# Taking 22 products of zeros out of TensorE's program ahead of its first products on data

## The chip, the cores and the metric

The kernel runs on one core of a Trainium2 chip. The metric is the device time of one execution in microseconds (us). An execution is taken by the hardware profiler as well; its span runs from the first to the last instruction, and a little time lies around it.

## What is computed

One transformer layer in float32 on x of shape (4, 256, 256): a layer norm, then grouped-query attention (4 groups of 4 heads, head size 128, rotary positions, causal) and a gated feed-forward block that keeps the two largest of every four hidden values, both added to x.

```python
xn = _layernorm(x)
q = _rope(einsum('bim,ghmd->bghid', xn, w_aq)); k = _rope(einsum('bim,gmd->bgid', xn, w_ak))
v = einsum('bim,gmd->bgid', xn, w_av)
p = softmax(causal(einsum('bghid,bgjd->bghij', q * m, k * m)))
attn = einsum('bghid,ghdm->bim', einsum('bghij,bgjd->bghid', p, v), w_ao)
h = silu(einsum('bsh,hi->bsi', xn, w_gate)) * einsum('bsh,hi->bsi', xn, w_up)
out = x + attn + einsum('bsi,ih->bsh', _sparsify_2to4(h), w_down)
```

## The kernel before

There is one program per engine (TensorE, VectorE, ScalarE, GpSimd, and SyncE for the transfers). Each runs strictly in the order written out by hand, and the engines meet by semaphores. Each program has `first_batch()` for batch 0, a loop `batch(it)` over batches 1 to 3, and `after_batches()`. Products are split: a value is held as a high part and a low remainder, and `product` (L1003) issues three matmuls (high by high, high by low, low by high).

In batch 0 the weights arrive as 512 KB pieces. For each, ScalarE copies the high part (`split_hi`, L453) and VectorE (L680) or GpSimd (L360, L363) subtracts it to get the low part. These pieces lie in buffers that are used for other things later: the pieces `GATE0_W`, `GATE1_W`, `UP0_W` and `O2_W` lie where `w_down` is loaded, so `load_down` (L303) waits until their low parts are made. SyncE's queue has `load_down` directly ahead of `spread_inverses(0, 0)` (L267), which stores the inverted row sums of the softmax and reads them back spread over all partitions.

TensorE's batch 0 begins with `warm_up(18)` (L1009): it waits for `warm_ready`, given by VectorE's `fill_warm` (L683), and multiplies a bfloat16 tile of zeros, 128 by 128 by 512, 18 times into the bank `acc`, which nobody reads then. `transpose_xn(0)` (L1014) follows as soon as VectorE has normalized the input, then `keys(0)` (L1034, two banks of 12 products) and `queries(0, 0)` (L1040, two banks of 12). Then come `warm_up(4)` and `gate_and_up(0, 0, (0, 1))` (L1057): two members of 12 products each, which need the low parts `wg_lo` (VectorE) and `wu_lo` (GpSimd) and a bank that VectorE has emptied of the queries. `scores(0, 0)` comes behind them.

VectorE's batch 0 fills `warm`, normalizes, splits `wk_lo`, makes `xt_lo` (L727), rotates the keys bank by bank (L737 to L739), splits `wg_lo` (L680), rotates the queries, and so on. GpSimd splits `wo_lo` and `wq_lo`, adds the two parts of the rotated keys (L374), splits `wu_lo` and adds the queries. ScalarE makes the high parts, then `silu` of the first gate member (L524), `kt_hi`, `wg_hi` of `GATE1_W`, the second `silu`, and `wo_hi` of `O2_W`.

Of the kernel before, what the change touches and what calls it, by code (L numbers as in the profile page):

```python
# [12 lines left out]
P = 128  # L13
# [5 lines left out]
def layer_program(nc, x, w_aq, w_ak, w_av, w_ao, w_gate, w_up, w_down, cos, sin, identity, causal, out):  # L19
    B, T, M = x.shape  # L20
    G, H, _, D = w_aq.shape
    I = w_gate.shape[1]
    KC = M // P
# [32 lines left out]
    with ExitStack() as ctx:  # L56
        def sb(name, shape, dt=F32):
            return ctx.enter_context(nc.sbuf_tensor(name, shape, dt))

        def sem(name):  # L60
            return ctx.enter_context(nc.semaphore(name))
# [48 lines left out]
        warm = sb("warm", [P, BANK], BF16)  # L110
# [12 lines left out]
        acc = banks[:, 7, :]  # L123
# [4 lines left out]
        warm_ready = sem("warm_ready")  # L128
# [137 lines left out]
        def _(sp):  # L266
# [20 lines left out]
            def load(k):  # L287
                source, target, _, _, _ = pieces[k]
                if last_in_place(k):
                    piece_split(sp, last_in_place(k)[-1])  # L290
                sp.dma_start(target, source).then_inc(stage_loaded[PLACE_OF[k]], 16)
# [689 lines left out]
        def _(pe):  # L981
# [24 lines left out]
                pe.matmul(out, left_hi, right_lo, start=False, stop=False, skip_group_check=shared)  # L1006
                return pe.matmul(out, left_lo, right_hi, start=False, stop=stop, skip_group_check=shared)  # L1007

            def warm_up(products):  # L1009
                pe.wait_ge(warm_ready, 1)  # L1010
                for _ in range(products):
                    pe.matmul(acc, warm[:, 0:P], warm[:], start=True, stop=True)

            def transpose_xn(it):  # L1014
                if isinstance(it, int):
                    pe.wait_ge(ident_loaded, 16)
                pe.wait_ge(xn_ready, it + 1)
                for c in range(KC):
                    bank_free(it, use_of(it, "transpose_xn") + c)
                    for t in range(TT):  # L1020
                        last = pe.transpose(pj[c][:, t * P:(t + 1) * P], xn[:, t, c * P:(c + 1) * P], ident[:])
                    last.then_inc(pj_full, 1)
# [11 lines left out]
            def keys(it):  # L1034
                wait_count(pe, xt_ready, it, KC, KC)
                if isinstance(it, int):
                    piece_split(pe, K_W)
                project(it, use_of(it, "keys"), lambda c, h: wk_hi[:, c, h], lambda c, h: wk_lo[:, c, h])

            def queries(it, g):  # L1040
                if isinstance(it, int):
                    piece_split(pe, QUERY_W[g])
                project(it, use_of(it, f"queries{g}"), lambda c, h: wq_hi[:, g, c, h], lambda c, h: wq_lo[:, g, c, h])

            def values(it):
                if isinstance(it, int):
                    piece_split(pe, V_W)
                for t in range(TT):
                    bank_free(it, use_of(it, "values") + t)
                    rows = slice(t * P, (t + 1) * P)  # L1050
                    for c in range(KC):
                        last = product(pj[t], xt_hi[:, c, rows], xt_lo[:, c, rows],
                                       wv_hi[:, c].rearrange("p g d -> p (g d)"),
                                       wv_lo[:, c].rearrange("p g d -> p (g d)"), c == 0, c == KC - 1)
                    last.then_inc(pj_full, 1)

            def gate_and_up(it, a, members):  # L1057
                if isinstance(it, int):
                    piece_split(pe, GATE_W[a])
                    piece_split(pe, UP_W[a])  # L1060
                for r in members:
                    bank_free(it, piece_use(it, a, r))
                    for j, (hi, lo) in enumerate(((wg_hi, wg_lo), (wu_hi, wu_lo))):
                        for c in range(KC):
                            last = product(pj[r % 2][:, j * T:(j + 1) * T], hi[:, a, c, r], lo[:, a, c, r],
                                           xt_hi[:, c], xt_lo[:, c], c == 0, c == KC - 1)
                    last.then_inc(pj_full, 1)
# [42 lines left out]
            def transpose_p(it, g, blocks=range(3)):  # L1110
                n = it * G + g

                for j in blocks:
                    p = (p0[:], p1[:, :, 0:P], p1[:, :, P:T])[j]
                    if j < 2:
                        wait_count(pe, o_scaled, n, TT, j + 1 - TT)
                        pe.wait_ge(p_exp, n * TT + j + 1)
                    else:
                        pe.wait_ge(pt_ready, n * 3 + 1)
                    for h in range(H):  # L1120
                        last = pe.transpose(tp[(5 * g + j) % 2][:, h * P:(h + 1) * P], p[:, h], ident[:])  # L1121
                    last.then_inc(tp_full, 1)

            def weigh_values(it, g, tiles=range(TT)):
                n = it * G + g
                heads = slice(g * D, (g + 1) * D)
                pairs = (((0, 0),), ((0, 1), (1, 2)))
                for t in tiles:
                    pe.wait_ge(pt_ready, n * 3 + 2 + t)
                    for k, j in pairs[t]:  # L1130
                        last = product(tp[(5 * g + 3 + t) % 2], v_hi[:, k, heads], v_lo[:, k, heads],
                                       pt_hi[:, j].rearrange("p h q -> p (h q)"),
                                       pt_lo[:, j].rearrange("p h q -> p (h q)"), k == 0, k == t)
                    last.then_inc(o_full, 1)

            def project_heads(it, g, tiles=range(TT)):
                n = it * G + g
                if not isinstance(n, int) or n < G:
                    piece_split(pe, HEADS_W[g])
                if g == 0 and 0 in tiles and not isinstance(n, int):  # L1140
                    pe.wait_ge(out_ready, it)

                for t in tiles:
                    pe.wait_ge(o_ready, n * TT + t + 1)
                    for h in range(H):
                        last = product(acc[:, t * M:(t + 1) * M], ot_hi[:, t, h], ot_lo[:, t, h], wo_hi[:, g, h],
                                       wo_lo[:, g, h], g == 0 and t == 0 and h == 0, g == G - 1 and h == H - 1,
                                       shared=True)
                closing = G - 2 if isinstance(it, int) and it == B - 1 else G - 1
                if g == closing and TT - 1 in tiles:  # L1150
                    last.then_inc(acc_full, 1)
# [12 lines left out]
            def project_down(it, a, tiles=range(TT)):  # L1164
                n = it * A + a + 1
                pe.wait_ge(kept_ready, n)
                pe.wait_ge(wd_loaded, 16)
                for t in tiles:
                    for r in range(R):
                        last = pe.matmul(acc[:, t * M:(t + 1) * M], hid[:, r, t * P:(t + 1) * P], wd[:, a, r],  # L1170
                                         start=False, stop=False, skip_group_check=True)
                if isinstance(n, int) and n == B * A and TT - 1 in tiles:
                    last.then_inc(down_full, 1)

            def first_batch():
                warm_up(18)
                transpose_xn(0)
                keys(0)
                queries(0, 0)
                warm_up(4)  # L1180
                gate_and_up(0, 0, (0, 1))
                scores(0, 0)
                queries(0, 1)
                transpose_p(0, 0, (0, 1))
                values(0)
                scores(0, 1)
                queries(0, 2)
                transpose_p(0, 0, (2,))
                weigh_values(0, 0, (0,))
                gate_and_up(0, 0, (2, 3))  # L1190
                weigh_values(0, 0, (1,))
                scores(0, 2, (0,))
                transpose_p(0, 1, (0,))
                scores(0, 2, (1,))
                transpose_p(0, 1, (1,))
                project_heads(0, 0, (0,))
                queries(0, 3)
                transpose_p(0, 1, (2,))
                weigh_values(0, 1, (0,))
                project_heads(0, 0, (1,))  # L1200
                project_down(0, 0)
                gate_and_up(0, 1, (0, 1))
                gate_and_up(0, 1, (2, 3))
                weigh_values(0, 1, (1,))
# [112 lines left out]
```

## Time and profile before

| | |
|---|---|
| median of 3 runs | 306.49 us (306.25 to 306.49) |
| profiled execution | 306.97 us, span 305.2 us |
| mean granted TensorE clock | 0.994 |
| TensorE matmul busy | 292.0 us, 96% of the span |
| VectorE busy | 246.9 us, 81% |
| ScalarE busy | 206.3 us, 68% |
| GpSimd busy | 147.5 us, 48% |

The busy shares are averages over the span. TensorE's is lower in the first 47 us, while weights arrive, than in the rest; so the first stretch is read from the chain of waits and from the instructions in order of time. A granted clock of 1.00 is 2.4 GHz, one of 0.50 is 1.2 GHz.

### The profile page before, as it was taken

The numbers are of one execution on the slowest core, as the hardware profiler recorded it, in microseconds if no ns is written. First come the engines' busy times: TensorE is split into PE (matmuls) and PEld (weight loads), VectorE is DVE, ScalarE is ACT, GpSimd is POOL, SyncE is SP. The second block draws the span as 40 slices with busy tenths as digits, with TensorE's granted clock in tenths as the row PEclk, the third lists the DMA queues.
The fourth block names the chain that finished last, engine by engine and source line by source line (L and its number), as shares of the span: only waits on it lengthen the run. The fifth ranks groups of instructions, "written<-read, shape, count | busy, mean of one in ns | idle before, by whom it ended". The sixth has DMA issues, their size and how long they took to land.

```text
span 305.2 us, 6126 instructions
## 1 busy us (share of the span) xinstructions
PE 292.0 (96%) x2109; PEld 270.5 (89%) x2109; DVE 246.9 (81%) x459; ACT 206.3 (68%) x484; POOL 147.5 (48%) x115
## 2 busy tenths in 40 slices
PE   8579899999999999999999999999999999999896
PEld 2468788999998999999999999999999999999794
DVE  3899897959979587978979677987988767997945
ACT  3789968869446877568465886668464886848441
POOL 1697998393591536035391615234292534335030
PEclk9979999999999999999999999999999999999999
DMA  7993452023030010122030020132030001120231
GB/s 218 346 311 102 168 141 81 1 71 70 5 71 2 1 55 18 39 69 62 9 71 0 0 51 20 34 71 52 19 71 0 0 25 46 34 71 26 48 71 35
DMA packets 23247, 19.72 MB, mean 65 GB/s; under 512 B 3008, under 2 KB 21952, under 8 KB 23232
## 3 DMA queue, kind: packets, MB, share of 16 engines
q1 hardware_dynamic: 23232, 19.53, 24.1%
q8 instruction: 8, 0.13, 0.2%
q14 instruction: 7, 0.06, 0.1%
HBM read 18.22 MB, written 1.31 MB: 64 GB/s over the span
## 4 chain that ended last, share of the span: by engine, by line
PE 78%; DVE 13%; DMA 6%; issue 2%; ACT 1%; POOL 0%; SPq 0%; DVEq 0%
PE banks L1005 20%; PE banks L1007 19%; PE banks L1006 19%; PE banks L1170 8%; PE banks L1121 6%; PE banks L1084 4%; DMA inv_row<-inverse_rows 3%; DMA inverse_rows<-row_inv_t 2%; DVE rot L737 1%; DVE rot L738 1%; DVE qt L739 1%; DMA x_sb<-in_L_attn_x_dram 1%; DVE p L694 1%; DVE wv_lo L680 1%; DVE neg_max L757 1%
## 5 line engine op out<-in xcount | busy, mean ns | idle before, releaser
L374 POOL TENSOR_TENSOR qt<-qt,rot 128x512 f32<-128x512 f32 x32 | 41.0, 1287 | 57.6 <-DVE qt L739 57.6
L391 POOL TENSOR_TENSOR ot_lo<-heads_t,ot_hi 128x512 fp32r<-128x512 f32 x30 | 38.6, 1288 | 40.6 <-ACT ot_hi L512 40.6
L772 DVE TENSOR_TENSOR pt_lo<-banks,pt_hi 128x512 fp32r<-128x512 f32 x48 | 32.2, 681 | 17.6 <-ACT pt_hi L505 17.6
L482 ACT ACTIVATE p<-banks,neg_max 128x256 f32<-128x256 f32 x64 | 29.7, 490 | 18.6 <-DVE neg_max L757 18.6
L1005 PE MATMUL banks<-xt_hi,wq_hi 128*128 128x256 f32 x128 | 37.1, 290 | 3.1 <-POOL wq_lo L363 2.4
L1005 PE MATMUL banks<-wo_hi,ot_hi 128*128 128x256 f32 x128 | 37.6, 294 | 0.3 <-DVE ot_lo L806 0.3
L505 ACT CAST pt_hi<-banks 128x512 fp32r<-128x512 f32 x48 | 28.3, 597 | 12.1 <-PE banks L1121 11.8
L1007 PE MATMUL banks<-xt_hi,wq_lo 128*128 128x256 f32 x128 | 36.3, 283 | 0.0
L1006 PE MATMUL banks<-xt_lo,wq_hi 128*128 128x256 f32 x128 | 36.3, 283 | 0.0
L1007 PE MATMUL banks<-wo_hi,ot_lo 128*128 128x256 f32 x128 | 35.9, 281 | 0.0
L1006 PE MATMUL banks<-wo_lo,ot_hi 128*128 128x256 f32 x128 | 35.9, 281 | 0.0
L737 DVE TENSOR_TENSOR rot<-banks,sin_t 64x512 f32<-64x512 f32 x40 | 27.7, 693 | 4.7 <-PE banks L1007 3.5
L499 ACT ACT_TABLE_LOAD x24 | 30.8, 1283 | 0.4
L1170 PE MATMUL banks<-wd,hid 128*128 128x256 f32 x128 | 29.2, 380 | 0.4 <-DVE hid L837 0.4
L1121 PE MATMUL banks<-ident,p 128*128 128x128 f32 x192 | 27.7, 273 | 1.9 <-ACT p L482 1.0
L1005 PEld LDWEIGHTS banks<-xt_hi,wq_hi 128*128 128x128 f32 x128 | 24.8, 194 | 3.9 <-POOL wq_lo L363 2.6
L512 ACT CAST ot_hi<-heads_t 128x512 fp32r<-128x512 f32 x30 | 18.5, 618 | 14.2 <-DVE heads_t L787 14.2
L738 DVE TENSOR_TENSOR rot<-banks,sin_t 64x512 f32<-64x512 f32 x40 | 27.4, 684 | 0.5
L472 ACT ACTIVATE p<-banks,neg_max 128x128 f32<-128x128 f32 x64 | 22.7, 373 | 7.3 <-DVE neg_max L753 7.2
L1170 PEld LDWEIGHTS banks<-wd,hid 128*128 128x128 f32 x128 | 23.8, 190 | 3.7 <-DVE hid L837 0.6
L524 ACT ACTIVATE hid<-banks 128x256 f32<-128x256 f32 x32 | 12.3, 384 | 20.2 <-PE banks L1007 19.9
L1005 PEld LDWEIGHTS banks<-wo_hi,ot_hi 128*128 128x128 f32 x128 | 24.1, 188 | 1.6 <-issue 0.9
(132 smaller groups left out, 934.9 us busy)
## 6 DMA issues: line engine op xcount, KB each, us to landing
inv_row<-inverse_rows SPq DMA_DIRECT2D x16, 512.0 KB, 5.0
x_sb<-in_L_attn_x_dram SPq DMA_DIRECT2D x4, 256.0 KB, 5.9
wd<-in_L_ffn_w_gate_dram SPq DMA_DIRECT2D x2, 512.0 KB, 6.0
inv_row<-in_L_attn_w_aq_dram SPq DMA_DIRECT2D x2, 512.0 KB, 8.4
wd<-in_L_ffn_w_down_dram SPq DMA_DIRECT2D x1, 1024.0 KB, 5.0
stage<-in_L_attn_w_ao_dram SPq DMA_DIRECT2D x2, 512.0 KB, 5.2
out_dram<-x_sb SPq DMA_DIRECT2D x3, 256.0 KB, 2.2
p<-in_L_attn_w_ak_dram SPq DMA_DIRECT2D x1, 512.0 KB, 4.3
```

The source lines that it names most:

```text
L374: pool.tensor_tensor(target, target, rot[:, i], ALU.add).then_inc(rope_done, 1)
L391: pool.tensor_tensor(ot_lo[:, t], heads_t[:, t], ot_hi[:, t].bitcast(F32), ALU.subtract).then_inc(o_ready, 1)
L482: e = act.activation(p1[:, h], s1[:, h // 2, h % 2 * T:(h % 2 + 1) * T], ACT.Exp, bias=neg_max[:, 1, h:h + 1], accum_out=row_sum[:, g % 2, ...
L499: act.preload_act_table_set(name)
L737: dve.tensor_tensor(rot[0:HALF, i], src[HALF:D], over_heads(sin_t[HALF:D], 2), ALU.mult)
L738: dve.tensor_tensor(rot[HALF:D, i], src[0:HALF], over_heads(sin_t[0:HALF], 2), ALU.mult)
L772: dve.tensor_tensor(pt_lo[:, j], tp[(5 * g + j) % 2].rearrange("p (h q) -> p h q", h=H), pt_hi[:, j].bitcast(F32), ALU.subtract).then_inc( ...
L1005: pe.matmul(out, left_hi, right_hi, start=start, stop=False, skip_group_check=shared)
L1006: pe.matmul(out, left_hi, right_lo, start=False, stop=False, skip_group_check=shared)
L1007: return pe.matmul(out, left_lo, right_hi, start=False, stop=stop, skip_group_check=shared)
L1121: last = pe.transpose(tp[(5 * g + j) % 2][:, h * P:(h + 1) * P], p[:, h], ident[:])
L1170: last = pe.matmul(acc[:, t * M:(t + 1) * M], hid[:, r, t * P:(t + 1) * P], wd[:, a, r], start=False, stop=False, skip_group_check=True)
```

## The change

TensorE's helper `warm_up` and its two calls are removed: the 18 products of zeros ahead of `transpose_xn(0)` and the 4 between `queries(0, 0)` and `gate_and_up(0, 0, (0, 1))`, each with its wait for `warm_ready`. The fill of the zero tile on VectorE stays, as does all else.

```diff
-            def warm_up(products):
-                pe.wait_ge(warm_ready, 1)
-                for _ in range(products):
-                    pe.matmul(acc, warm[:, 0:P], warm[:], start=True, stop=True)
-
             def first_batch():
-                warm_up(18)
                 transpose_xn(0)
                 keys(0)
                 queries(0, 0)
-                warm_up(4)
                 gate_and_up(0, 0, (0, 1))
                 scores(0, 0)
```

## Rows read from the trace of the kernel before

**Rows 1.** Windows: stretch, busy us per engine (instructions), PEclk, DMA share, GB/s.

```profile
0.00:46.76 46.76, 37.90 (x233) 30.36 (x233) 38.46 (x77) 35.19 (x64) 35.92 (x29) 0.96 0.71 212
46.76:279.00 232.24, 232.15 (x1730) 220.60 (x1731) 190.16 (x347) 159.44 (x391) 107.08 (x84) 1.00 0.15 36
```

**Rows 2.** Chain that ended last, 0 to 62 us: start, length, what.

```profile
9.66 0.39 PE banks L1005
...
11.42 0.69 DVE rot L737
...
15.64 0.65 DVE wg_lo L680
...
35.44 3.79 DMA inverse_rows<-row_inv_t
...
46.76 0.50 PE banks L1005
```

**Rows 3.** Timeline, 0 to 30 us: start, length, instruction, [idle before, releaser].

```profile
1.43 6.18 PE L1012 MATMUL banks<-warm 128*128 128x512 bf16 x18 [1.43 <-DVE row_inv L687]
...
1.83 0.15 PEld L1012 LDWEIGHTS banks<-warm 128*128 128x128 bf16 x1 [0.28 <-issue]
...
5.67 1.44 PEld L1012 LDWEIGHTS banks<-warm 128*128 128x128 bf16 x7 [0.28 <-issue]
...
7.88 0.63 PE L1021 MATMUL banks<-ident,beats 128*128 128x128 f32 x4 [0.27 <-DVE beats L720]
```

**Rows 4.** Windows of one microsecond, columns as in rows 1.

```profile
3.00:4.00 1.00, 1.00 (x4) 0.34 (x3) 0.00 (x0) 0.00 (x0) 0.00 (x0) 1.00 1.08 351
...
16.00:17.00 1.00, 1.00 (x7) 1.00 (x7) 1.00 (x1) 1.00 (x2) 1.00 (x2) 0.51 1.17 315
...
19.00:20.00 1.00, 1.00 (x7) 0.69 (x6) 0.95 (x3) 0.80 (x1) 1.00 (x1) 0.79 1.18 297
...
22.00:23.00 1.00, 0.94 (x8) 0.97 (x9) 0.99 (x2) 0.98 (x2) 1.00 (x1) 1.00 0.67 242
```

**Rows 5.** Timeline of TensorE, 0 to 45 us: keys, queries, zeros, gate.

```profile
11.03 0.28 PE L1007 MATMUL banks<-xt_hi,wk_lo 128*128 128x256 f32 x1
...
12.39 0.28 PE L1007 MATMUL banks<-xt_hi,wk_lo 128*128 128x256 f32 x1
15.03 0.38 PE L1005 MATMUL banks<-xt_hi,wq_hi 128*128 128x256 f32 x1 [2.37 <-POOL wq_lo L363]
...
16.93 0.41 PE L1005 MATMUL banks<-xt_hi,wq_hi 128*128 128x256 f32 x1
...
18.85 0.41 PE L1005 MATMUL banks<-xt_hi,wq_hi 128*128 128x256 f32 x1
...
19.47 1.04 PE L1012 MATMUL banks<-warm 128*128 128x512 bf16 x4
22.06 0.36 PE L1005 MATMUL banks<-xt_hi,wg_hi 128*128 128x256 f32 x1 [1.54 <-POOL wu_lo L363]
```

**Rows 6.** Lines L680, L374 and L363: ns min/median/max, first and last start.

```profile
L680 DVE TENSOR_TENSOR wk_lo<-p,wk_hi x2: 684/684/685, 7.7 to 8.3; 128x512 fp32r<-128x512 f32 x2
L680 DVE TENSOR_TENSOR wg_lo<-wd,wg_hi x2: 1560/1809/2058, 15.6 to 17.0; 128x512 fp32r<-128x512 f32 x2
...
L374 POOL TENSOR_TENSOR kt<-kt,rot x8: 1287/1294/2022, 14.9 to 220.9; 128x512 f32<-128x512 f32 x8
...
L363 POOL TENSOR_TENSOR wu_lo<-wd,wu_hi x2: 1532/1897/2262, 18.2 to 20.4; 128x512 fp32r<-128x512 f32 x2
```

**Rows 7.** Timelines of ScalarE, GpSimd, SyncE, 8 to 62 us; then L272's landings.

```profile
23.78 0.39 ACT L524 ACTIVATE hid<-banks 128x256 f32<-128x256 f32 x1 [0.34 <-PE banks L1007]
...
27.50 1.04 ACT L453 CAST wo_hi<-wd 128x1024 fp32r<-128x1024 f32 x1
...
34.05 0.37 SPq L306 DMA_DIRECT2D wd<-in_L_ffn_w_down_dram  x1
...
DMA to landing us min/median/max: 1.4/1.4/3.8
```

## Prediction
> **What bounds the kernel now.** I read the busy time by stretches first. From 46.76 us to 279 us TensorE is busy 232.15 of 232.24 us at a granted clock of 1.00, so whatever moves the point where it gets into stride moves the end by the same amount [rows 1]. All of the change lies ahead of that point, in a stretch where TensorE is busy 37.90 of 46.76 us [rows 1]. So the question is which chain ends at 46.76, and whether the 22 products shorten anything on it.
>
> The chain of waits gives the answer, read from the top [rows 2]. TensorE is on it only from 9.66, for the first 12 products of the keys; then VectorE takes over at 11.42 and, with the transfer of the row inverses at 35.44, holds it to 46.76. The products of zeros are not on it. Next I read TensorE's instructions in order of time for the zeros themselves [rows 3], and the granted clock by microseconds [rows 4].
>
> The 18 zeros start at 1.43 and take 6.18 us [rows 3]. Their weight loads come 0.427 us apart from 1.83 to 5.67 (ten loads, nine steps), then seven take 1.44 us, 0.21 each [rows 3]. The ratio is two: the first ten ran at 1.2 GHz, and from about 5.7 the engine ran at 2.4 GHz. The granted clock says 1.00 at 3 to 4 us all the same [rows 4]; I take the spacing, since it is a duration, and read the 1.00 as a record that begins with the first change. Later the two views agree: 0.51 at 16 to 17 us and 0.79 at 19 to 20 us [rows 4], while products on data go from 0.113 us apart (11.03 to 12.39, 12 steps) to 0.213 (16.93 to 18.85, 9 steps) [rows 5]. That fall came after TensorE had stood idle 2.37 us until 15.03 [rows 5]; the rise came after some 3.4 us of unbroken products. The four later zeros run 19.47 to 20.51, then TensorE waits 1.54 us until 22.06 for GpSimd's `wu_lo` [rows 5], and the clock stays up [rows 4].
>
> The rule of the Trainium skill that speaks against this change is in "TensorE: Matmul & The Clock Gate", section "What's actually happening": the low clock is the resting state, and activity lifts it. The trace agrees by the 0.427 us spacing, against its own clock view.
>
> **The change part by part.**
>
> *What the 22 products cost where they stand.* Nothing that ends last. The 18 end at 7.61, and the transposes they stand ahead of start at 7.88, released by VectorE's `xn` [rows 3]. The four end at 20.51, ahead of a wait to 22.06 [rows 5]. Taking them out frees no time: at most the 0.27 us of idle ahead of the transposes [rows 3], and that is the time in which VectorE's `xn` ends and is passed on. The wait on `warm_ready` goes too; nothing queues behind it, and VectorE's fills stay.
>
> *Keys at half clock.* Without zeros TensorE's first work is the four transposes at 7.88 (0.63 us now [rows 3]); at half clock they end some 0.4 us later. VectorE splits `wk_lo` (two halves of 0.684 us from 7.7 on [rows 6], so to about 9) before it turns to `xt_lo`, which the keys wait for; that hides most of it, and I estimate that 0.1 us shows (bounds 0 and 0.4). The keys then start at 9.76. The first bank is 12 products: 12 x (0.213 - 0.113) = 1.20 us more. VectorE's rotation moves from 11.42 to 12.72, +1.30. The second bank is needed when VectorE has finished the first, three operations later; the two banks now take 11.42 to 15.64 [rows 2], 2.11 each, so at 14.83. The two half-rate stretches in the trace lasted 4.3 us (from 1.43) and 3.4 us, so the clock should be back by 13.2 to 14.1; the 24th product then starts by 14.4 and the bank is full by 14.8 (now VectorE starts 0.39 us after the 12th product begins). So the rotated keys end at 15.64 + 1.30 = 16.94; if half clock lasts through all 24 products, 12.78 + 0.1 + 2.4 = 15.28 instead of 14.83, and 0.45 us more.
>
> *What is late next: VectorE's `wg_lo` against GpSimd.* Behind the rotation VectorE splits `wg_lo` [rows 2] while GpSimd adds the keys and then splits `wu_lo`. The rows show these two block each other: `wk_lo`, same size, takes 0.684 us alone, `wg_lo` 1.56 and 2.06; the addition 1.29 against 2.02 in the worst case; a half of `wu_lo` 1.53 against 2.26 [rows 6]. From the end of the key rotation to that of `wu_lo` it is now 22.06 - 0.1 - 15.64 = 6.3 us. Part of it is the first key addition, still running at 15.64 (14.9 + 1.29 = 16.2 [rows 6]). With the keys 1.3 us late, that addition is over (GpSimd ends `wq_lo` at about 15 as before, since TensorE's queries are released by it at 15.03 [rows 5]). What is left in a row is 2 x 0.684 + 1.29 + 2 x 1.53 = 5.72 us, so `wu_lo` ends at 16.94 + 5.72 = 22.66, +0.7. This holds if VectorE gets in first, which needs no signal from another engine. If GpSimd gets in first, VectorE's second half comes after the first half of `wu_lo`: 16.94 + 1.29 + 0.68 + 1.53 + 0.68 = 21.12, and the first query bank is freed one rotation later, 2.1 us, at 23.2; the gate products then start 1.2 us late. I take +0.7, the nearer to the rows' own order; the ends are +0.6 (one row more or less of hand-over) and +1.6 (GpSimd first, with the 0.45).
>
> *Gate and up at half clock.* The queries (24 products from 15.03) run at full clock and end by about 18.5, as the second bank waits for the later keys. With no zeros TensorE then idles some 4 us to 22.7, longer than the 2.37 us that ended in a fall. So the first gate products run at half: 12 x 0.100 = +1.20 us on the first member. Bounds: 0 (no fall), and 1.20 for this member, since half-rate stretches lasted longer than the 2.6 us that it takes.
>
> The Trainium skill, "TensorE: Matmul & The Clock Gate", section "HAM oscillation — how this bites in real kernels", says that a wait between bursts puts the clock back and the next burst starts slow. The trace agrees with 0.51 at 16 us.
>
> *How that reaches the end.* The first `silu` waits on this member (23.78 now), and ScalarE runs without a pause from there to `wo_hi` at 27.50; GpSimd's `wg_lo` follows, and it releases the 1 MB load of `w_down` at 34.05 [rows 7]. The store of the row inverses is queued right behind it on the same queue: 3.79 us where the median of the 16 is 1.4 [rows 7]. So the store lands with that load, and VectorE's own path there has about 3.8 - 1.4 = 2.4 us to spare; the late gate member, and not the late keys, sets it. Shift: 0.7 + 1.2 = 1.9 us, to the store, to 46.76, to the end. The profiled execution took 306.97 us (span 305.2 plus 1.8 around it), 0.48 above the median of the runs, 306.49; against its own time the sum is 308.9, against the median 308.4.
>
> **The rivals.**
>
> *Rival 1: the clock does not fall before gate and up.* For it: it stayed up after 19.47 with 1.04 us of zeros and 1.54 us of idle [rows 5]. Against it: the idle is now about 4 us. Only the 0.7 us of late `wu_lo` is left: 307.2.
>
> *Rival 2, not slower: the keys are late by less than what `wg_lo` and GpSimd swallow, and gate and up keep the clock.* The place is VectorE's `wg_lo` at 15.64: it now waits 0.6 us for the first key addition. It decides at a delay of 0.6 us, that is if the clock comes up within the first five products of the keys. Then the first key addition ends as VectorE arrives, and `wu_lo` is where it was: 306.5. Against it: ten zeros ran at half before the clock came up [rows 3], and the transposes ahead of the keys are only 0.63 us of work. A shift in how the two engines interleave could even give some tenths back.
>
> *Rival 3: half clock lasts longer, over gate, up and the scores behind them.* With the whole second member at half there is 1.2 us more on TensorE than in the first, and each microsecond of the scores at half is one more. It decides when TensorE, and no longer the first `silu`, brings the next work late: the rows show no price for that, so I put some 1.5 us (the second member and a little of the scores) beyond the forecast, 309.9. For it: half clock at the start lasted 4.3 us, and the two members at half are 24 x 0.213 = 5.1. Against it: it lasted 3.4 in the other case.
>
> *Rival 4: the change does not do what it says, because the clock is up from the start, as the clock view has it at 3 us [rows 4].* Then the zeros are idle work, and 306.5 stays. Against it: 0.427 us a product.
>
> **How the numbers follow.** Forecast, keys and gate both at half: 0.64, 308.4 (307.7 to 309.3 by its own bounds). Rival 1: 0.14, 307.2. Rival 2: 0.07, 306.5. Rival 3: 0.12, 309.9. Rival 4: 0.03, 306.5. A measurement tells about 0.2%, 0.6 us, from no change. Faster by more than that can only come out of rival 2's interleaving: 0.03. Same: the rest of rivals 2 and 4 and a third of rival 1, 0.12. Slower: 0.85. The range takes in rival 1 and most of rival 3: 307.1 to 309.8.
>
> **What would show it.** In the profile after: keys 0.21 us apart at first and VectorE's rotation at about 12.7; queries at 0.11; `wu_lo` ending at about 22.7; gate products 0.21 apart with a granted clock near 0.5; the first `silu` near 25.7; the load of `w_down` near 36; and TensorE's unbroken stretch from about 48.7 and as long as now. Gate products 0.11 apart would be rival 1; keys 0.11 apart from the start, rival 4. The forecast is wrong if the late load of `w_down` does not carry to the end, or if VectorE and GpSimd interleave in another order.

## The result, and the profile after

The changed kernel takes 308.8 us (median of 4 executions, 308.54 to 309.14) against 306.49 (306.25 to 306.68): ratio 1.0064, 95% interval 1.0045 to 1.0084, so 2.3 us slower. Its profiled execution took 308.54 us with a span of 306.7, against 306.97 and 305.2 before: between the two profiles there are 1.5 to 1.6 us to find, somewhat less than between the medians.

First the windows of the changed kernel (columns as in rows 1 and 4). They answer to [rows 1] and [rows 4].

```profile
0.00:46.76 46.76, 31.37 (x199) 28.57 (x200) 37.05 (x75) 33.59 (x62) 34.23 (x28) 0.96 0.71 208
46.76:279.00 232.24, 232.17 (x1735) 220.78 (x1736) 190.76 (x346) 160.22 (x392) 107.60 (x84) 1.00 0.13 37
...
10.00:11.00 1.00, 1.00 (x5) 1.00 (x6) 0.16 (x2) 0.49 (x2) 0.68 (x1) 1.00 1.07 369
...
23.00:24.00 1.00, 1.00 (x7) 1.00 (x8) 0.99 (x2) 0.38 (x1) 1.00 (x1) 0.72 0.10 37
24.00:25.00 1.00, 1.00 (x6) 1.00 (x6) 1.00 (x4) 0.00 (x0) 0.75 (x2) 0.50 0.90 278
```

The long stretch is as full as before (232.17 of 232.24 us), so the loss lies ahead of it. TensorE is busy 6.5 us less in the first stretch (31.37 for 37.90) and arrives later. The clock stands at 0.72 and 0.50 where the gate products run, at 23 to 25 us, and the dip that the kernel before had at 16 us is gone. At 10 to 11 us the view says 1.00, and only five products fall into that microsecond, against 11 in the kernel before.

TensorE's timeline (start, length, instruction, idle before and releaser) answers to [rows 3] and [rows 5]:

```profile
7.80 1.09 PE L1016 MATMUL banks<-ident,beats 128*128 128x128 f32 x4 [7.80 <-DVE beats L720]
9.81 0.58 PE L1005 MATMUL banks<-xt_hi,wk_hi 128*128 128x256 f32 x1 [0.92 <-DVE xt_lo L727]
...
12.32 0.41 PE L1007 MATMUL banks<-xt_hi,wk_lo 128*128 128x256 f32 x1
...
13.17 0.30 PE L1005 MATMUL banks<-xt_hi,wk_hi 128*128 128x256 f32 x1
...
18.49 0.28 PE L1007 MATMUL banks<-xt_hi,wq_lo 128*128 128x256 f32 x1
22.96 0.36 PE L1005 MATMUL banks<-xt_hi,wg_hi 128*128 128x256 f32 x1 [4.19 <-POOL wu_lo L363]
...
23.39 0.36 PE L1005 MATMUL banks<-xt_hi,wg_hi 128*128 128x256 f32 x1
23.55 0.41 PE L1006 MATMUL banks<-xt_lo,wg_hi 128*128 128x256 f32 x1
...
25.04 0.41 PE L1007 MATMUL banks<-xt_hi,wu_lo 128*128 128x256 f32 x1
```

The four transposes take 1.09 us for 0.63. The 12th key product starts at 12.32, not 11.03; the clock comes up at about 13.1, with the 15th. TensorE then idles 4.19 us. The second to the fourth gate product still start 0.12 us apart (23.15 to 23.39), and from the fifth on they are 0.213 apart.

The chain of waits of the changed kernel (start, length, what), beside [rows 2]:

```profile
12.85 0.69 DVE rot L737
...
17.15 1.99 POOL kt L374
19.15 3.72 POOL wu_lo L363 x2
...
22.96 0.36 PE banks L1005
...
36.73 3.98 DMA inverse_rows<-row_inv_t
40.72 5.17 DMA inv_row<-inverse_rows
45.90 0.70 DVE qt L739
...
46.65 0.39 PE banks L1005
```

GpSimd's `kt` and `wu_lo` and then TensorE's gate products have come onto it. Before, VectorE held that stretch alone. Whether the read of the inverses (40.72) is what the rotation at 45.90 waits for is taken up below.

### The profile page after: what moved, and what is told of

It is laid out like the page before. It is cut to its first block, busy times and chain, and to the rows that moved or that the text cites. A ratio compares the mean times of both kernels' runs of the same rounds, so it can differ in the third digit from the quotient of the medians.

```text
span 306.7 us, 6082 instructions
## 1 busy us (share of the span) xinstructions
PE 286.7 (93%) x2087; PEld 269.8 (88%) x2087; DVE 246.9 (80%) x459; ACT 206.2 (67%) x484; POOL 147.6 (48%) x115
## 4 chain that ended last, share of the span: by engine, by line
PE 81%; DVE 8%; DMA 6%; POOL 2%; issue 1%; ACT 1%; SPq 0%; DVEq 0%
PE banks L1005 21%; PE banks L1007 20%; PE banks L1006 20%; PE banks L1165 8%; PE banks L1116 6%; PE banks L1079 4%; DMA inv_row<-inverse_rows 3%; DMA inverse_rows<-row_inv_t 2%; POOL wu_lo L363 1%; PE banks L1101 1%; DMA x_sb<-in_L_attn_x_dram 1%; DVE rot L738 1%; DVE rot L737 1%; DVE qt L739 1%; POOL kt L374 1%
## 5 line engine op out<-in xcount | busy, mean ns | idle before, releaser
L374 POOL TENSOR_TENSOR qt<-qt,rot 128x512 f32<-128x512 f32 x32 | 41.1, 1293 | 57.7 <-DVE qt L739 57.7
L1006 PE MATMUL banks<-xt_lo,wq_hi 128*128 128x256 f32 x128 | 35.5, 278 | 0.0
L1007 PE MATMUL banks<-xt_hi,wq_lo 128*128 128x256 f32 x128 | 35.5, 277 | 0.0
L1005 PEld LDWEIGHTS banks<-xt_hi,wq_hi 128*128 128x128 f32 x128 | 24.1, 188 | 1.8 <-POOL wq_lo L363 1.2
```

Source lines behind the costliest of these rows:

```text
L374: pool.tensor_tensor(target, target, rot[:, i], ALU.add).then_inc(rope_done, 1)
L1005: pe.matmul(out, left_hi, right_hi, start=start, stop=False, skip_group_check=shared)
```

## The experiments

Each comparison is with the kernel before on the same chip in the same hours. Each diff says in its first line which kernel it starts from.

**One half of the change at a time.** The first three runs take out one group of zeros, the other, or replace the second by a bridge; the fourth is the changed kernel again.

```diff
 # the 18 alone (from the kernel before)
-                warm_up(18)
```

> Only the 18 zeros ahead of the transposes are out; the 4 ahead of gate and up stay. Theory (keys late by 1.3 us, which VectorE and GpSimd carry to the gate products as +0.7 to +0.9; and a fallen clock in gate and up adds 0.9 to 1.2): the keys' rotation near 12.85 us, the gate products at about 22.9; the 4 zeros now run at about 18.8 to 19.7 and leave 3.2 us of idle, so the clock may fall all the same. Time +0.7 to +0.9 us if it stays up, up to +2.0 if it falls. Rival A (only the gate's clock matters, the early delay is swallowed): 0 if the clock stays up. Rival B (only the 18 matter): all of the +2.3 us.

```diff
 # the 4 alone (from the kernel before)
-                warm_up(4)
```

> Only the 4 zeros ahead of gate and up are out. Theory: keys as in the kernel before, gate products at 22.06 us as before; TensorE idle from 19.63 to 22.06, 2.4 us, as long as the idle after which the clock fell in the kernel before; so part of the 24 gate products at half clock, first silu 0.4 to 1.2 us late, time +0.3 to +1.2 us. Rival A (only the gate's clock matters): +2.3. Rival B (only the 18 matter): 0.

```diff
 # the 18 out, 16 in place of the 4 (from the kernel before)
-                warm_up(18)
-                warm_up(4)
+                warm_up(16)
```

> The 18 zeros are out, and the 4 ahead of gate and up are 16, which bridge TensorE's idle from about 18.8 to 22.2 us. Theory: keys late as without zeros, gate products at about 22.9 us but all at full clock, 0.115 us apart; first silu near 24.6; time +0.7 to +0.9 us, which is the price of the late keys alone. Rival A (only the gate's clock matters): 0. Rival B (only the 18 matter): +2.3.

> The changed kernel once more, beside the others on the same chip. Theory: +1.5 to +2.6 us, with half clock in the first 15 or so keys and in most of the first gate products; where the granted clock's mean is 0.989 in place of 0.994, one more stretch at half clock that costs a few tenths. If the 2.3 us came from the run rather than from the change, it comes out within 0.6 us of before.

| run | median, us | ratio to before (307.38 us) | 95% interval |
|---|---|---|---|
| 18 out | 308.23 | 1.0037 | 1.0019 to 1.0055 |
| 4 out | 308.04 | 1.0015 | 0.9999 to 1.0030 |
| 18 out, 16 at the gate | 308.38 | 1.0032 | 1.0022 to 1.0042 |
| all 22 out | 309.09 | 1.0056 | 1.0037 to 1.0076 |

The third row is the price of late keys with the gate's clock kept up: 0.0032 x 307.4 = 1.0 us. The second is the price of the gate's clock with the keys on time: 0.5 us, with an interval that just touches nothing. Together 1.4; all 22 out measured 1.7, and the intervals are too wide to show that the two prices add. The rival "only the gate's clock" falls: it wanted 0 in the third row. "Only the 18" wanted the whole loss in the first and third rows and nothing in the second; the medians speak against it, but the interval of the second row takes in 1 and those of the first and third overlap that of the fourth, so these ratios alone do not rule it out.

TensorE's timelines say that each run did what it was to do (where 16 or 4 zeros were issued, the trace has records of 15 and 3). The 18 out with 16 at the gate:

```profile
19.05 3.40 PE L1012 MATMUL banks<-warm 128*128 128x512 bf16 x15
23.25 0.36 PE L1005 MATMUL banks<-xt_hi,wg_hi 128*128 128x256 f32 x1 [0.80 <-POOL wu_lo L363]
```

The 4 out:

```profile
21.96 0.46 PE L1005 MATMUL banks<-xt_hi,wg_hi 128*128 128x256 f32 x1 [2.43 <-POOL wu_lo L363]
```

The 18 out:

```profile
18.95 0.81 PE L1012 MATMUL banks<-warm 128*128 128x512 bf16 x3
23.12 0.35 PE L1005 MATMUL banks<-xt_hi,wg_hi 128*128 128x256 f32 x1 [3.37 <-POOL wu_lo L363]
```

And a microsecond of the gate products in the windows of the same three, in the same order (columns as in rows 1):

```profile
24.00:25.00 1.00, 1.00 (x11) 1.00 (x10) 1.00 (x3) 0.03 (x1) 0.77 (x2) 1.00 0.45 110
```

```profile
23.00:24.00 1.00, 1.00 (x7) 1.00 (x6) 1.00 (x4) 0.28 (x1) 0.76 (x2) 0.50 0.55 178
```

```profile
24.00:25.00 1.00, 1.00 (x11) 1.00 (x10) 1.00 (x3) 0.12 (x1) 0.74 (x2) 1.00 0.69 175
```

With a bridge of zeros the gate products start no earlier than in the changed kernel (23.25 for 22.96), and 11 fall into the microsecond at 1.00. With the 4 out they start on time (21.96), and 7 fall into it at 0.50.

The mean granted clock of each execution separates this further, though it does not say where the clock was low: in the kernel before it is the queries that ran at half clock (16 to 19.5 us). It was 0.988 or 0.989 in all 12 executions with the 4 out, and 0.994 in 26 of 29 of the kernel before. With the 18 out it was 1.00 in 8 of 12, which took 307.75 to 308.42 us (median 308.16), all above the median of the kernel before; the four at 0.989 to 0.994 took 308.08 to 310.05 (median 309.44). So late keys cost about 0.8 us where the mean clock reads 1.00, and where it does not, the time is 1.3 us longer still, for which "only the 18" has no place. That this is the gate products is likely and not shown for these four: with ten zeros for eighteen (below), the clock fell in the gate products behind the 4 zeros and a wait of 3.31 us, while in the profile shown here it stayed up over 3.37 us. The 4 zeros do not always hold it.

**Ten zeros for eighteen.** The first ten of the 18 had run at half clock, so I asked whether they were enough.

```diff
 # from the kernel before
-                warm_up(18)
+                warm_up(10)
```

> 10 zeros ahead of the transposes in place of 18; the 4 stay. In the kernel before the first ten ran at half clock and ended near 5.7 us, where the clock came up. Theory (what the zeros give is a clock that is up when the keys start): if it comes up and stays up over the 2 us of idle, the keys are 0.113 us apart and the time is before, 0 within 0.6 us; if it does not, the keys are at half and the time is that of the run without the 18, +0.9 to +1.3 us. Rival (the zeros act by standing in the queue, not by the clock): something in between, in proportion to their number.

Measured: 308.64 us against 307.13, ratio 1.0051 (1.0030 to 1.0073), as dear as taking the 18 out or dearer.

```profile
1.43 4.45 PE L1012 MATMUL banks<-warm 128*128 128x512 bf16 x10 [1.43 <-DVE row_inv L687]
7.80 1.09 PE L1021 MATMUL banks<-ident,beats 128*128 128x128 f32 x4 [1.92 <-DVE beats L720]
9.81 0.58 PE L1005 MATMUL banks<-xt_hi,wk_hi 128*128 128x256 f32 x1 [0.92 <-DVE xt_lo L727]
10.19 0.41 PE L1006 MATMUL banks<-xt_lo,wk_hi 128*128 128x256 f32 x1
10.40 0.41 PE L1007 MATMUL banks<-xt_hi,wk_lo 128*128 128x256 f32 x1
```

The zeros end at 5.88, TensorE idles 1.92 us, and transposes (1.09 us) and keys (0.213 apart) run at half as if there had been no zeros. The rival that zeros act by their number falls: ten of 18 gave nothing back. In this run the mean clock was 0.978 to 0.994 in every execution, so the time holds more than the keys, and it is the spacing that says that they were at half. What the other eight zeros do in the kernel before is to carry the engine on to 0.27 us ahead of the first products on data.

**How the lateness gets to the end.** The prediction had it pass through the 1 MB load of `w_down` and the store queued behind it. This edit puts the store first, in the kernel before and in the changed one.

```diff
 # SyncE's first_batch, in both kernels
-                load_down()
                 spread_inverses(0, 0)
+                load_down()
```

> The kernel before (22 zeros in) with the load of w_down queued behind the first store and read of the row inverses in place of ahead of them. Theory of the prediction (the store waits behind that load, and this sets the end of the first stretch): the store lands in about 1.4 us in place of 3.8, the read starts near 36.9 us, and VectorE's first scaling of heads waits on its own queue alone, which is free at 45.0 in place of 45.4: -0.2 to -0.4 us against before. Rival: the store is hidden anyway, 0.

> The changed kernel (no zeros) with the same move of the load of w_down. Theory of the prediction in its strict form (the late gate member reaches the end through the load of w_down and the store behind it): with that link cut most of the loss is gone, 0 to +0.7 us against before. Rival, from the chain of the changed kernel (the same lateness also comes down ScalarE's exponentials and values to VectorE's third query rotation, which now ends at 46.6): the loss stays, +1.2 to +1.7 us against before.

Measured: 306.99 us, ratio 0.9994 (0.9975 to 1.0013), on the kernel before; 309.15 us, ratio 1.0059 (1.0040 to 1.0079), on the changed one, both against 307.13. The chain of the changed kernel with the store first:

```profile
37.45 1.45 DMA inverse_rows<-row_inv_t
...
38.92 7.05 DMA inv_row<-inverse_rows
...
46.38 0.70 DVE qt L739
...
47.12 0.39 PE banks L1005
```

The store now lands in 1.45 us in place of 3.98, as predicted. The read behind it takes longer with the load beside it, 7.1 us to landing in place of 6.0, but lands at 46.0 all the same, before VectorE ends the rotation of the third queries (`qt`, 47.08). TensorE starts behind that rotation at 47.12. So in this run neither the store nor the read holds anything up, and the loss is 1.8 us (0.0059 x 307.13), no smaller than the 1.7 us measured without the move on another chip. The link through `w_down` is not needed for the loss: the rotation brings it as well.

That does not make the link idle. VectorE waits for the read only behind the rotation, at its scaling of the heads, and one product of TensorE (`pt_hi`, `v_hi`) needs both: VectorE's work behind the scaling, and the 12 gate products that TensorE runs behind the rotation. The rotation's last instruction and the scaling, in the kernel before and then in the changed one; then the scaling and that product with the 18 alone out:

```profile
44.31 0.69 DVE L739 TENSOR_TENSOR qt<-banks,cos_t 128x512 f32<-128x512 f32 x1
45.41 0.69 DVE L787 TENSOR_TENSOR heads_t<-banks,inv_row 128x512 f32<-128x512 f32 x1 [0.41 <-issue]
```

```profile
45.90 0.69 DVE L739 TENSOR_TENSOR qt<-banks,cos_t 128x512 f32<-128x512 f32 x1
46.80 0.69 DVE L787 TENSOR_TENSOR heads_t<-banks,inv_row 128x512 f32<-128x512 f32 x1 [0.20 <-issue]
```

```profile
46.86 0.69 DVE L787 TENSOR_TENSOR heads_t<-banks,inv_row 128x512 f32<-128x512 f32 x1 [0.80 <-issue]
...
48.20 0.50 PE L1005 MATMUL banks<-pt_hi,v_hi 128*128 128x512 f32 x1 [0.41 <-DVE pt_lo L772]
```

In the kernel before, the product (46.76) starts behind VectorE, so the read ends last. In the changed kernel the rotation at 45.90 has no idle time ahead of it, although the chain names the read there; the read lands at 46.72, and TensorE runs from the rotation through the gate products to 48.17 without a pause, so the rotation ends last, by some 0.1 us. With the 18 out (0.80), with the 4 out (0.70) and with 16 zeros at the gate (0.57) VectorE waits for the read and TensorE for VectorE: there the path of the prediction is the one that ends last. Two paths carry the lateness, and they end close to each other.

The traces show where the late rotation comes from. ScalarE's first exponentials and TensorE's wait for them, first in the kernel before, then in the changed one:

```profile
29.85 0.37 ACT L472 ACTIVATE p<-banks,neg_max 128x128 f32<-128x128 f32 x1
...
33.23 0.66 PE L1121 MATMUL banks<-ident,p 128*128 128x128 f32 x4 [0.98 <-ACT p L482]
```

```profile
25.56 0.38 ACT L524 ACTIVATE hid<-banks 128x256 f32<-128x256 f32 x1 [2.17 <-PE banks L1007]
...
31.50 0.37 ACT L472 ACTIVATE p<-banks,neg_max 128x128 f32<-128x128 f32 x1
...
34.88 0.65 PE L1116 MATMUL banks<-ident,p 128*128 128x128 f32 x4 [0.99 <-ACT p L482]
...
48.17 0.48 PE L1005 MATMUL banks<-pt_hi,v_hi 128*128 128x512 f32 x1
```

The first `silu` is 1.78 us late (23.78 to 25.56), the exponentials 1.65, the transposes of p that wait for them 1.65, and the product that stood at 46.76 1.41 (48.17). The lateness keeps its size along ScalarE's queue. In the profiles of all ten kernels here whose ScalarE order is that of the kernel before, the exponentials start 5.9 to 6.1 us behind the first `silu`, and the last instruction of the rotation 14.4 to 14.8 us behind them, whether the `silu` came at 23.78 or at 26.14.

**An attempt to shorten ScalarE's queue, which settled nothing.** If that queue is the carrier, moving ScalarE's split of O2 out of it should help the changed kernel and not the kernel before.

```diff
 # ScalarE, on top of the store first
                 silu(0, 0, (1,))
-                split_hi(O2_W)
...
                 p_high(0, 0, (1,))
+                split_hi(O2_W)
 # GpSimd: O2 goes behind rotary_sums(0, 4); in the second pair Q2 also comes straight behind Q1
```

> The kernel before with the w_down load behind the first store and read (as in the run with that move alone), and with ScalarE's split of O2 (1.04 us at 27.50) taken from between the second silu and the first exponentials to behind the first two transposed blocks of p; GpSimd's half of it moves behind the query addition. Theory (ScalarE's queue from the first silu on carries the gate member's lateness): in the kernel before, VectorE's maximum ends at 29.63 and the exponentials start at 29.85, so ScalarE has only 0.2 us to give: 0 to -0.3 us against before. Rival (ScalarE does not matter): 0.

> The changed kernel with both of these moves. Theory: without zeros the exponentials wait 0.9 us on ScalarE's queue (31.50, with the maximum done at 30.6), so taking 1.04 us of its work out of the way gives back 0.5 to 0.9 us of the loss: +0.8 to +1.3 us against before. Rival (the lateness goes down another path, VectorE's or TensorE's own): the loss stays, +1.5 to +1.9 us.

> The kernel before with the load of w_down behind the first store and read, ScalarE's split of O2 behind the first transposed blocks of p, and on GpSimd the split of Q2 straight behind that of Q1, GATE1 next, O2 behind the query addition (so that Q2, which held TensorE's third queries for 1.9 us in the last two runs, is no longer late). Theory (ScalarE's queue from the first silu on carries the lateness to the exponentials and on to TensorE): ScalarE has 0.2 us to give here, 0 to -0.3 us against before; GpSimd's Q2 may now block VectorE's wv_lo, up to +1.

> The changed kernel with the same moves. Theory (the exponentials wait for ScalarE's queue, 31.50 in place of 29.85, and TensorE's transposes of p, the values, the scores and the third queries follow them without a pause): taking 1.04 us off that queue gives back 0.3 to 0.9 us, +0.8 to +1.4 against before. Rival (TensorE's or VectorE's own lateness would bring it to the end as well): the loss stays at +1.6 to +1.9.

Measured: 1.0148 (1.0122 to 1.0174) and 1.0123 (1.0097 to 1.0150) for the first pair; 1.0048 (1.0029 to 1.0066) and 1.0084 (1.0052 to 1.0116) for the second. All four missed what I expected, by other waits that the moves made. In the first pair TensorE's third queries wait for GpSimd's Q2, which the move had put behind O2 (the kernel before with O2 later):

```profile
43.67 0.39 PE L1005 MATMUL banks<-xt_hi,wq_hi 128*128 128x256 f32 x1 [1.94 <-POOL wq_lo L363]
```

In the second pair GpSimd's Q2 runs beside VectorE's `wv_lo`, and the exponentials wait for VectorE's maximum. The changed kernel with Q2 first, line L680 by min, median and max in ns, then its timeline:

```profile
L680 DVE TENSOR_TENSOR wv_lo<-stage,wv_hi x2: 1755/1770/1784, 26.8 to 28.5; 128x512 fp32r<-128x512 f32 x2
```

```profile
31.58 0.37 ACT L472 ACTIVATE p<-banks,neg_max 128x128 f32<-128x128 f32 x1 [0.72 <-DVE neg_max L753]
```

A half of `wv_lo` takes 1.77 us here; in the changed kernel's own profile it takes 0.68. Between the two kernels of a pair the difference is smaller than without the moves (the changed kernel 0.25% faster in the first pair, 0.36% slower in the second; with the store first alone it was 0.65% slower), but the intervals overlap and other waits set the time. So ScalarE's queue as the carrier is read from the traces and not shown by a run.

The Trainium skill, "SBUF — State Buffer", section "Who interferes with whom", says that a VectorE operation with two operands in SBUF and a GpSimd operation that reads SBUF exclude each other: the second to issue waits until the first has finished. The trace agrees in kind: 1.77 us against 0.68.

**Eight zeros at the gate.**

```diff
 # from the kernel before
-                warm_up(4)
+                warm_up(8)
```

> The kernel before with 8 zeros in place of 4 ahead of gate and up; they fit in the idle up to 22.06 us when they run at full clock. Theory (the zeros work by the clock of the gate products alone): executions whose mean granted clock is 0.989 become rarer, and the median is 0 to -0.4 us against before. Rival (the zeros cost time by standing ahead of the gate products): +0.3 to +0.9 us.

Measured: 307.20 us against 307.66, ratio 0.9989 (0.9975 to 1.0004). No execution of 12 had a mean clock of 0.989, against 3 of 17 of the kernel before. The interval takes in 1, so this is no proven gain; it does rule out the rival's +0.3 us and more. No version here beats the kernel before clearly.

## Why the prediction was right, and where not

Forecast 308.4 (307.1 to 309.8), slower with a chance of 0.85; measured 308.8.

*The zeros cost nothing where they stood:* right. The transposes start at 7.80 for 7.88, and the keys no earlier for it.

*Keys at half clock:* right to 0.13 us. VectorE's rotation starts at 12.85 (forecast 12.72), from keys 0.213 us apart. The clock came up at 13.1, 0.1 ahead of the 13.2 to 14.1 forecast. In other runs it came up later, and with the 18 out and 16 at the gate the half clock outlasted all 24 key products: there the second bank was late as well, the 0.45 us that was kept as a bound.

*`wg_lo` against GpSimd:* right in kind, 0.2 us short. `wu_lo` ends at 22.87 (forecast 22.66), so the gate starts 0.90 late and not 0.7. The price of late keys alone, isolated, is 1.0 us (0.7 to 1.3 by the interval), in a run whose profile has the gate 1.19 late (23.25).

*Gate and up at half clock:* the clock fell, but in the profile this term was mis-sized. The forecast had the whole first member at half, 1.20 us. In the profile three of the 12 products still ran at full clock: from the first gate product to the first `silu` it takes 25.56 - 22.96 = 2.60 us against 23.78 - 22.06 = 1.72 before, so 0.88. At the end of the kernel it was worth 0.5 us alone. This and the last term erred in opposite directions, and their sum at the first `silu`, 1.78, is close to the 1.9 forecast: that is luck. The profile is of the one execution of the four with a mean clock of 0.994; the other three had 0.989. The changed kernel's second profile, at 0.989, shows what that means. There the granted clock is 1.00 at 20 to 21 us and 0.50 at 21 to 22, ahead of the gate:

```profile
23.14 0.55 PE L1005 MATMUL banks<-xt_hi,wg_hi 128*128 128x256 f32 x1 [4.22 <-POOL wu_lo L363]
...
26.14 0.38 ACT L524 ACTIVATE hid<-banks 128x256 f32<-128x256 f32 x1 [2.73 <-PE banks L1007]
```

The member takes 3.00 us, 1.28 more than before: all of it at half, as the forecast had it.

The prediction's sentence that the trace agrees with a slow start after a wait, "with 0.51 at 16 us", does not fit the rows. Behind the wait of 2.37 us some eight query products ran at full clock first, and the fall came at 16:

```profile
15.00:16.00 1.00, 0.97 (x8) 0.97 (x9) 1.00 (x2) 1.00 (x1) 1.00 (x1) 1.00 1.16 309
```

The gate products at full clock in the profile after look the same, and they are what the term left out.

*How that reaches the end:* this step was half right. "The late gate member, and not the late keys, sets it", by way of the load of `w_down` and the store behind it: the load is late as forecast (35.73, forecast 36), the read behind the store lands 1.4 us late (46.72 for 45.34), and in three of the runs that path ends last. What failed is that it was taken to be the only one. The same lateness comes down a second path, ScalarE's exponentials and what follows on TensorE and VectorE. In the kernel before, VectorE had finished its third rotation at 45.00 and waited only 0.41 us for the read; in the changed kernel that rotation ends last, and with the store first the loss stays 1.8 us. I read one chain and took the path beside it to be free. Nor does the gate member alone set it: late keys with the gate's clock up cost 1.0 us.

*The time:* the profiles differ by 1.57 us and the medians by 2.31; on another chip the changed kernel came out 1.7 us slower. I had worked from the profiled execution of before, which was 0.48 above its median, and moved the sum over to the median; the executions of the changed kernel differ in how long the clock was low (0.989 to 0.994), so a sum from one execution can hardly be better than this.

*Rivals:* the first (clock stays up in the gate) is what happens in 8 of 12 executions when only the 18 are out, and not without any zeros: no execution of the changed kernel had a mean clock of 1.00. The second (late keys swallowed) falls with the +1.0 us of the third run. The third (half clock over the second member and the scores) came in part: it ended at about 26.8 in the profile and at 27.8 in the second one, late in the second member and ahead of the scores. It did not cost what the rival said, as ScalarE was still at other work when the second member was ready (27.5; its `silu` starts at 28.85). The fourth falls with the spacing of the keys.

## What to carry to other kernels

Products without use can be worth their place when TensorE has idle time before work on the path: price them by what the next useful products do at half clock, not by their own time. Here they had to reach up to that work: ten zeros that ended 1.9 us early bought nothing. When lateness is to be followed to the end, look for every path that ends within the size of the effect of the chain; cutting the one that the chain names does not help if another ends 0.4 us earlier. And before a step of a chain is believed, look whether the instruction that it leads to was idle at all.

## What the runs showed of the hardware that I had not expected

The granted clock in these profiles reads 1.00 up to the first fall that they show, also where products are 0.213 us apart (10 to 11 us above). So a mean clock of 1.00, as in the run with 16 zeros at the gate, does not say that no product ran at half: its keys did. The Trainium skill, "TensorE: Matmul & The Clock Gate", section "Seeing it yourself", warns against trusting each clock event of a trace; the trace agrees by this spacing.

The length of the idle time alone did not decide whether the clock fell. In one profile it stayed up over 3.37 us behind the 4 zeros, in another it was down after 2.43 us without them, and in the changed kernel it fell at 23.4 in one profile, after the first products, and during the idle time, at about 21 us, in the other. Without any zeros it also stayed up once over 3.23 us, ahead of the queries (the run with eight zeros at the gate):

```profile
15.85 0.39 PE L1005 MATMUL banks<-xt_hi,wq_hi 128*128 128x256 f32 x1 [3.23 <-POOL wq_lo L363]
```
